# Second pass of a two-pass kernel: ScalarE scales the router's logits tile by tile, the reciprocal-root chain has 12 operations and begins between the gating halves, and z is taken in even steps

## The chip, the cores and the metric

The kernel runs on one core of one Trainium2 chip. The metric is the device time of one execution in microseconds (us); lower is better. TensorE multiplies matrices into PSUM, VectorE and ScalarE compute elementwise and can read PSUM, GpSimd computes elementwise in SBUF only, and SyncE issues most transfers. Each engine works through its own instructions in order; semaphores tie them together.

## The reference, cut to what matters

`x` has shape 1 x 512 x 512 x 128. Everything is float32.

```
xn  = ln(x)                                     # over the 128 channels, eps 1e-6
a   = sigmoid((xn @ Wa1 + ba1) * (xn @ Wa2 + ba2))   # 16 channels
b   = sigmoid((xn @ Wb1 + bb1) * (xn @ Wb2 + bb2))
g   = sigmoid(xn @ Wg + bg)                     # 128 channels
z   = einsum('bikc,bkjc->bijc', a, b)           # 16 products of 512 x 512
y   = x + g * (ln(z, ln2_g, ln2_b) @ Wz + bz)
t   = y flattened to (1, 512*512, 128)
u   = ln(t)                                     # eps 1e-5
logits = u @ gate_w.T + gate_b                  # 64 experts
probs  = softmax(logits, over all tokens); take the 8 best tokens of each expert
pooled = sum of the chosen u, weighted; two-layer gelu network for each expert
out = t + the experts' outputs, weighted and added at the chosen tokens
```

The token index and the expert are thus found by a maximum over all 262,144 tokens. Each token's logits must be divided by that token's standard deviation before tokens are compared.

## The kernel before, in words

The 512 x 512 tokens are cut into 256 groups: 128 rows (the partitions) by 8 columns, called 8 tiles of 128 x 128. Pass one (`phase1`) goes through the groups once: it takes the statistics of x on VectorE (`bn_stats`), makes the scale by a chain of small operations on 128 x 16 numbers (two groups at a time; `norm_op`, `root_op`), scales on GpSimd, transposes and projects on TensorE, and writes `g` to DRAM and a and b to SBUF and DRAM.

Pass two (`phase2`, the engines' `body2`) goes through the 256 groups again, one step n for a group, eight steps (u = 0 to 7) in the body of a loop. Each engine's part of step n treats a different group, so that they work side by side:

- TensorE: the transposes of y of group n-1 (L1372, called T), the logits of group n-2 (L1379, W, eight products that the trace lists as 16), the product with Wz for group n+1 (L1351, H), in even steps the four products of one z step (L1338), in every fourth step the turning of zn (L1344), and at the end the transposes of the logits of group n-3 (L1408, LT) into PSUM bank 6.
- ScalarE: the copy of the transposed y of group n-1 out of PSUM (L711, to yT, one buffer, so it waits for the W that read the last one: `since(act, l_psum, n - 1)`), the negated maximum of group n-4 (L716) and Exp in place in bank 6 for the sum of the softmax (L720), and in odd steps the square of z (L686).
- VectorE: the product with the gate g in two halves (L999), the 8 greatest logits of group n-4 (L1007), the scaling of the logits of group n-3 by the reciprocal deviation (L1016), the places of the greatest (L1021), in odd steps z out of PSUM (L932), the statistics of y (L1029, 8 a group), and in even steps the root chain for the two groups n-2 and n-1 (`root2_op`, L795 to L790), whose small operations stand between the statistics, since each needs the one before it.
- GpSimd: y = x + gated product, in two halves (L584 after the first half of the gate, L586 after the second), z's sums and zn.

The order on each engine is the order of the code; nothing is planned by a program. TensorE's last act in a step waits for ScalarE: `pe.wait_ge(logit_ready, m + 1)` and `since(pe, exp_done, m)` stand ahead of L1408, because bank 6 must be free of the Exp of the group before. VectorE's greatest logits wait for L1408 in turn (`lt_psum`), and Exp waits for both `max_done` and `cand_done` of VectorE. T waits for the sum y (`y_ready`), H for the gate of the group before (`gated`). Nineteen of the 128 z steps are made before the loop; every 16th pair of steps also closes the statistics of z for the next block (`finish`, `zfin_op`).

The lines of the functions follow.

Of the kernel before, what the change touches and what calls it, by code (L numbers as in the profile page):

```python
# [22 lines left out]
ROOT_CZ = math.sqrt(CZ)  # L23

SEED = 0x5F1FFFF9
SEED_GAIN = 0.703952253
SEED_STEP = 2.38924456
STEP_GAIN = 0.375 * SEED_GAIN
ROOT_UNIT = 1.0 / (ROOT_CZ * STEP_GAIN) ** 2
UNIT = 1.0 / STEP_GAIN ** 2  # L30

GT = 8
HT = GT // 2
# [5 lines left out]
NX1 = 8  # L39
NX = 4  # L40

CH1 = 15
CH2 = 13
CH3 = 13


def since(eng, sem, value):
# [5 lines left out]
def build(nc, x, Wa1, ba1, Wa2, ba2, Wb1, bb1, Wb2, bb2, ln2_g, ln2_b, Wg, bg, Wz, bz,  # L53
# [31 lines left out]
    with ctx:  # L85
# [545 lines left out]
        def _(act):  # L631
# [66 lines left out]
            def body2(r, h, rr):  # L698
                for u in range(U2):
                    n = r * U2 + u  # L700
                    if h == NSLAB - 1:
                        if u == 0:
                            act.wait_ge(z_psum, NZ)
                        for i in range(E // GS):
                            e = (r - h * (GS // U2)) * (U2 * E // GS) + u * (E // GS) + i
                            act.dma_start(w_sb[:, e], weight1[e, 0:CZ, :]).then_inc(w1_in, 16)
                    k = n - 1
                    if valid(k):
                        act.wait_ge(y_psum, n)
                        since(act, l_psum, n - 1)  # L710
                        A.activation(yT, psum[:, 2:4, :], ACT.Copy).then_inc(yt_ready, 1)  # L711
                    m, v = n - 4, (u - 4) % U2
                    if valid(m):
                        b, s = v // 4, v % 4
                        act.wait_ge(max_done, m + 1)
                        A.activation(negmax[:, v % 2], cand[:, b, s, 0:1], ACT.Copy, scale=-1.0).then_inc(neg_max, 1)  # L716
                        act.wait_ge(neg_max, m + 1)
                        act.wait_ge(cand_done, m + 1)
                        act.sem_inc(act_gate, 1)
                        A.activation(psum[:, 6, :], psum[:, 6, :], ACT.Exp, bias=negmax[:, v % 2],  # L720
                                     accum_out=cand[:, b, s, K:K + 1]).then_inc(exp_done, 1)
                    if valid(m) and v % 4 == 3:
                        act.wait_ge(exp_done, m + 1)
                        act.sem_inc(act_gate, 1)
                        at = slice(m - 3, m + 1) if isinstance(m, int) else bass.ds(m - 3, 4)
                        act.dma_start(cand_dram[:, at, :], cand[:, b]).then_inc(cand_stored[b], 16)
                        act.dma_start(place_dram[:, at, :], place[:, b]).then_inc(cand_stored[b], 16)
                    step = z_step(r, h, rr, u - 1) if u % 2 == 1 else None
                    if step:
                        square(*step, (u // 2 + NPRE) % 2)  # L730
                    if u % ZB == 1 and valid(n) and turns(r, h, rr, u):
                        move_znt(7, (u // ZB + 1) % 2, r * (U2 // ZB) + u // ZB + 1)
# [14 lines left out]
        def _(dve):  # L747
# [21 lines left out]
                V.tensor_scalar(w_z[:, j, :], wz_fold, z_mask[:, j:j + 1], None, ALU.mult)  # L769
            V.drain().then_inc(weights_ready, 1)  # L770

            def root_op(i, v, y, t):

                if i == 0:
                    return V.tensor_scalar(t.bitcast(I32), v.bitcast(I32), 1, None, ALU.arith_shift_right)
                if i == 1:
                    return V.tensor_scalar(y.bitcast(I32), t.bitcast(I32), -1.0, float(SEED), ALU.mult, ALU.add)
                if i == 2:
                    return V.tensor_tensor(t, y, y, ALU.mult)
                if i == 3:  # L780
                    return V.scalar_tensor_tensor(t, t, -1.0, v, ALU.mult, ALU.mult)
                if i == 4:
                    return V.scalar_tensor_tensor(y, t, SEED_STEP, y, ALU.add, ALU.mult)
                if i == 5:
                    return V.tensor_tensor(t, y, y, ALU.mult)
                if i == 6:
                    return V.scalar_tensor_tensor(t, t, SEED_GAIN ** 2, v, ALU.mult, ALU.mult)
                if i == 7:
                    return V.scalar_tensor_tensor(t, t, -10.0 / 3.0, t, ALU.add, ALU.mult)
                return V.scalar_tensor_tensor(y, t, 5.0, y, ALU.add, ALU.mult)  # L790

            def spread_op(i, st, tmp, eps):

# [9 lines left out]
            def norm_op(i, r, u, par, base):  # L803

                st, y, shift = st1[:, par], norm1[:, par, 0], norm1[:, par, 1]
                if i < 2:
                    spread_op(i, st, tmp1, EPS_C).then_inc(chain1, 1)
                elif i == 2:
                    V.tensor_tensor(tmp1[:, 2], st[:, :, 1], st[:, :, 4], ALU.add).then_inc(chain1, 1)
                elif i < 5:  # L810
                    dve.wait_ge(chain1, base + i)
                    dve.sem_inc(dve_gate, 1)
                    spread_op(i - 1, st, tmp1, EPS_C).then_inc(chain1, 1)
                elif i < 14:
                    dve.wait_ge(chain1, base + i)
                    dve.sem_inc(dve_gate, 1)
                    root_op(i - 5, tmp1[:, 1], y, tmp1[:, 3]).then_inc(chain1, 1)
                elif i == 14:
                    dve.wait_ge(chain1, base + i)
                    dve.sem_inc(dve_gate, 1)  # L820
                    V.scalar_tensor_tensor(tmp1[:, 2], tmp1[:, 2], -0.5, y, ALU.mult, ALU.mult).then_inc(chain1, 1)
                else:
                    dve.wait_ge(chain1, base + i)
                    dve.sem_inc(dve_gate, 1)
                    V.tensor_scalar(shift, tmp1[:, 2], 1.0, None, ALU.add).then_inc(norm_ready, 1)  # L825

            def body1(r):
                for u in range(U1):
# [46 lines left out]
                    stats(1)  # L875
                    if even:
                        chain(4)
                    else:
                        chain(15)
                    stats(2)  # L880
                    if even:
                        chain(5)
# [52 lines left out]
            def zfin_op(i, slab):  # L935
# [14 lines left out]
                elif i == 3:  # L950
                    V.tensor_tensor(z_var, z_var, z_tmp, ALU.add).then_inc(zfin_done, 1)
                else:
                    root_op(i - 4, z_var, z_scale, z_tmp).then_inc(zfin_done, 1)

            for zi in range(C):
                take_z(zi, 0, zi, 7 - zi % 2)
# [2 lines left out]
            for zi in range(C, NPRE):  # L959
                take_z(zi, 1, zi % C, 7 - zi % 2)  # L960

            def root2_op(i, par, base):

                st = st2[:, par]
                if i > 1:
                    dve.wait_ge(chain2, base + i)
                    dve.sem_inc(dve_gate, 1)
                if i < 4:
                    spread_op(i, st, tmp2, EPS_T).then_inc(chain2, 1)
                else:  # L970
                    root_op(i - 4, tmp2[:, 1], yroot[:, par], tmp2[:, 2]).then_inc(chain2, 1)

            def body2(r, h, rr):
                for u in range(U2):
# [7 lines left out]
                    def chain(*ops):  # L982
                        if chains:
                            for i in ops:
                                root2_op(i, cpar, cbase)

                    def finish(*ops):
                        if fin:
# [3 lines left out]
                    if valid(n):  # L992
# [1 line left out]
                        dve.wait_ge(h_psum, n + 1)  # L994
                        dve.wait_ge(g_loaded[s], (r * (U2 // NX) + u // NX + 1) * 16)
                        dve.sem_inc(dve_gate, 1)
                        for half, done in enumerate((gated_low, gated)):
                            tiles = yg[:, s, half * HT:(half + 1) * HT].rearrange("p t c -> p (t c)")
                            V.tensor_tensor(tiles, psum[:, half, :], tiles, ALU.mult).then_inc(done, 1)  # L999
                    m, v = n - 4, (u - 4) % U2  # L1000
                    b, s = v // 4, v % 4
                    if valid(m):
# [2 lines left out]
                            since(dve, cand_stored[b], chunk_of(r, u, 4) * 32)  # L1005
                        dve.sem_inc(dve_gate, 1)
                        V.max(out=cand[:, b, s, 0:K], in_=psum[:, 6, :]).then_inc(max_done, 1)  # L1007
                    k, w = n - 3, (u - 3) % U2
                    if valid(k):
                        dve.wait_ge(l_psum, k + 1)  # L1010
                        since(dve, lt_psum, k)
                        dve.sem_inc(dve_gate, 1)
                        dve.wait_ge(chain2, (r * (U2 // 2) + (u - 3) // 2 + 1) * CH2)
                        dve.sem_inc(dve_gate, 1)
                        root = yroot[:, w // 2 % 2, w % 2 * GT:(w % 2 + 1) * GT]
                        V.tensor_tensor(logit, psum[:, 4 + w % 2, :].rearrange("p (t e) -> p t e", e=E),  # L1016
                                        root.unsqueeze(2).to_broadcast([P, GT, E]), ALU.mult).then_inc(logit_ready, 1)
                    if valid(m):
                        dve.wait_ge(max_done, m + 1)
                        dve.sem_inc(dve_gate, 1)  # L1020
                        V.max_index(out=place[:, b, s], in_max=cand[:, b, s, 0:K], in_values=psum[:, 6, :]).then_inc(cand_done, 1)  # L1021
                    step = z_step(r, h, rr, u - 1) if u % 2 == 1 else None
                    if step:
                        take_z(*step, 7)
                    bn = valid(n)

                    def stats(t):
# [2 lines left out]
                            if t == GT - 1:  # L1030
                                last.then_inc(ybn_done, 1)

                    if chains:
                        dve.wait_ge(ybn_done, 2 * p + 2)
                        dve.sem_inc(dve_gate, 1)
                        chain(0, 1)
                    if bn:
                        dve.wait_ge(y_ready, n + 1)
                    if u == 2:
# [36 lines left out]
                    chain(9)  # L1076
                    if u == 2:
                        finish(5)
                    if u == 3:
                        finish(12)  # L1080
                    chain(10)
                    chain(11)
                    chain(12)

            phase2(dve, body2)

# [407 lines left out]
```

## Time and profile before

| what | value |
|---|---|
| median of 3 runs | 3085.29 us (3081.78 to 3092.1) |
| the profiled execution | 3084.8 us, its span 3083.1 us |
| TensorE busy | 2505.4 us, 81% |
| VectorE busy | 2589.4 us, 84% |
| GpSimd busy | 1748.8 us, 57% |
| ScalarE busy | 1354.6 us, 44% |
| mean granted clock of TensorE | 0.944 of full speed |

Busy shares are means over two passes and a tail with different limits, so they do not say which engine sets the time in a pass. The parts below therefore look at stretches, and inside a stretch at single steps.

### The profile page before, as it was taken

To read this page: it belongs to the slowest core of one execution; us is meant where nothing else is said; L and a number is where in the kernel's file an instruction comes from. 1 tells how busy PE (TensorE), PEld (TensorE's weight loads), DVE (VectorE), ACT (ScalarE), POOL (GpSimd) and SP (SyncE) were. 2 spreads that over 40 slices of the span, in tenths; PEclk is the share of its full clock that TensorE was granted. 3 is DMA by queue.
4 is the path that set the end of the run, shared out by engine and by line. 5 is a ranking of instruction groups with operands and counts; after the bars stand their busy time and mean duration, and the time that the engine had idled before them with its cause. 6 is when DMAs were issued, how large, how long until landed. Compare 5 with 4: busy or idle time off the path is not lost. (4 is left out here: it accounts for less than half of the span.)

```text
span 3083.1 us, 75376 instructions
## 1 busy us (share of the span) xinstructions
PE 2505.4 (81%) x16595; PEld 2079.9 (67%) x16595; DVE 2589.4 (84%) x10539; ACT 1354.6 (44%) x3008; POOL 1748.8 (57%) x2714
## 2 busy tenths in 40 slices
PE   5888888888888886788988888888888888877726
PEld 4777777777777775576776767667767666756514
DVE  6888888888888882699999998898999999998951
ACT  3766666666666663233333333333333333333310
POOL 4766666666666663565555555555555555544420
PEclk9999999999999998899999999999999989898957
DMA  4888888878887774687887877777777767788806
GB/s 157 256 253 247 254 248 247 253 248 251 247 250 251 250 243 148 204 280 257 272 279 255 278 270 247 242 255 260 267 257 270 264 237 269 258 289 319 319 31 222
DMA packets 276120, 763.25 MB, mean 248 GB/s; under 512 B 45563, under 2 KB 78781, under 8 KB 275645
## 3 DMA queue, kind: packets, MB, share of 16 engines
q1 hardware_dynamic: 246844, 739.94, 72.3%
q10 hardware_dynamic: 28416, 19.09, 2.1%
q8 instruction: 104, 1.70, 0.2%
q14 instruction: 244, 1.99, 0.2%
q0 software_dynamic: 512, 0.53, 0.1%
HBM read 471.74 MB, written 287.70 MB: 246 GB/s over the span
## 5 line engine op out<-in xcount | busy, mean ns | idle before, releaser
L518 POOL TENSOR_SCALAR arena<-arena 128x128 f32<-128x128 f32 x1792 | 776.3, 449 | 391.5 <-DVE arena L825 391.5
L1309 PE MATMUL psum<-w_all,arena 128*128 128x192 f32 x4096 | 913.4, 328 | 0.1
L1306 PE MATMUL psum<-ident,arena 128*128 128x128 f32 x2048 | 566.9, 277 | 180.5 <-DVE arena L849 159.9
L584 POOL TENSOR_TENSOR arena<-arena 128x512 f32<-128x512 f32 x256 | 324.3, 1267 | 679.0 <-DVE arena L999 450.3
L1309 PEld LDWEIGHTS psum<-w_all,arena 128*128 128x128 f32 x4096 | 627.8, 194 | 36.2 <-ACT arena L660 0.4
L711 ACT ACTIVATE arena<-psum 128x1024 f32<-128x1024 f32 x256 | 261.9, 1023 | 885.6 <-PE psum L1379 876.5
L855 DVE BATCH_NORM_STATS2 arena<-arena 128x6 f32<-128x128 f32 x2048 | 532.8, 282 | 1.7
L1029 DVE BATCH_NORM_STATS2 arena<-arena 128x6 f32<-128x128 f32 x2048 | 505.2, 282 | 11.2 <-POOL arena L586 8.9
L1379 PE MATMUL psum<-w_exp,arena 128*128 128x64 f32 x4096 | 510.0, 280 | 0.0
L1379 PEld LDWEIGHTS psum<-w_exp,arena 128*128 128x128 f32 x4096 | 504.9, 201 | 0.0
L652 ACT ACTIVATE arena<-psum 128x512 f32<-128x512 f32 x512 | 305.8, 597 | 357.5 <-PE psum L1309 351.9
L1306 PEld LDWEIGHTS psum<-ident,arena 128*128 128x128 f32 x2048 | 288.1, 141 | 253.8 <-issue 181.0
L1351 PE MATMUL psum<-w_z,arena 64*128 64x512 f32 x1024 | 307.0, 678 | 64.4 <-DVE arena L999 62.8
L999 DVE TENSOR_TENSOR arena<-psum,arena 128x512 f32<-128x512 f32 x512 | 328.0, 683 | 30.5 <-issue 17.1
L586 POOL TENSOR_TENSOR arena<-arena 128x512 f32<-128x512 f32 x256 | 324.0, 1266 | 0.0
L660 ACT ACTIVATE arena<-psum 128x512 f32<-128x512 f32 x512 | 310.2, 606 | 23.7 <-PE psum L1306 23.7
L1408 PE MATMUL psum<-ident,arena 128*128 128x128 f32 x1024 | 171.7, 294 | 155.1 <-ACT psum L720 155.0
L1372 PE MATMUL psum<-ident,arena 128*128 128x128 f32 x2048 | 293.7, 291 | 1.2 <-POOL arena L586 1.2
L1338 PEld LDWEIGHTS psum<-b_flat,arena 128*128 128x128 f32 x1024 | 193.2, 199 | 149.8 <-issue 116.6
L1408 PEld LDWEIGHTS psum<-ident,arena 128*128 128x128 f32 x1024 | 125.6, 150 | 248.8 <-issue 238.3
L1338 PE MATMUL psum<-b_flat,arena 128*128 (+1 forms) x1024 | 266.6, 406 | 31.8 <-DMA arena<-aT_dram 26.0
L1372 PEld LDWEIGHTS psum<-ident,arena 128*128 128x128 f32 x2048 | 256.1, 152 | 4.8 <-POOL arena L586 2.3
(187 smaller groups left out, 3123.2 us busy)
## 6 DMA issues: line engine op xcount, KB each, us to landing
arena<-in_x_dram SPq DMA_DIRECT2D x512, 512.0 KB, 4.5
gate_dram<-arena SPq DMA_DIRECT2D x256, 512.0 KB, 4.8
arena<-gate_dram SPq DMA_DIRECT2D x256, 512.0 KB, 5.8
out_dram<-arena SPq DMA_DIRECT2D x256, 512.0 KB, 3.1
arena<-aT_dram SPq DMA_DIRECT2D x128, 256.0 KB, 5.2
aT_dram<-arena SPq DMA_DIRECT2D x64, 256.0 KB, 3.1
b_flat<-in_L_ffn_weight_dram ACTq DMA_DIRECT2D x64, 256.0 KB, 5.5
b_flat<-in_L_ffn_weight_dram SPq DMA_DIRECT2D x32, 512.0 KB, 11.3
```

What stands on the lines that cost most here:

```text
L518: norm = G.tensor_scalar(x_in[:, s, t], x_in[:, s, t], norm1[:, par, 0, i + t:i + t + 1], norm1[:, par, 1, i + t:i + t + 1], ALU.mult, ALU ...
L584: G.tensor_tensor(yg[:, s, 0:HT], yg[:, s, 0:HT], xg[:, s, 0:HT], ALU.add)
L586: G.tensor_tensor(yg[:, s, HT:GT], yg[:, s, HT:GT], xg[:, s, HT:GT], ALU.add).then_inc(y_ready, 1)
L660: A.activation(xT1[:, half], psum[:, half, :], ACT.Copy).then_inc(xt_ready, 1)
L855: last = V.bn_stats(st1[:, u // 2 % 2, u % 2 * GT + t], x_in[:, u % NX1, t])
L999: V.tensor_tensor(tiles, psum[:, half, :], tiles, ALU.mult).then_inc(done, 1)
L1029: last = V.bn_stats(st2[:, u // 2 % 2, u % 2 * GT + t], yg[:, u % NX, t])
L1306: xt = PE.transpose(psum[:, half, t * P:(t + 1) * P], x_in[:, u % NX1, half * HT + t], ident[:, :])
L1309: pr = PE.matmul(psum[:, 2 + 2 * half + t // 2, at:at + 4 * C + CZ], xT1[:, half, t * P:(t + 1) * P], w_all[:, :], start=True, stop=True)
L1338: last = PE.matmul(psum[:, bank, 0:SLAB], at_in[:, slot, k], ba_all[:, k, c, z_cols(slab)], start=(k == 0), stop=(k == KB - 1))
L1372: last = PE.transpose(psum[:, 2 + t // HT, t % HT * P:(t % HT + 1) * P], yg[:, v % NX, t], ident[:, :])
L1379: last = PE.matmul(psum[:, 4 + v % 2, t * E:(t + 1) * E], yT[:, t * P:(t + 1) * P], w_exp[:, :], start=True, stop=True)
```

## The change

The eight tiles' logits of a group are scaled on ScalarE, one ACTIVATE Copy with a per-partition scale for each tile, instead of one VectorE product for the group. It stands after the copy of yT and ahead of the negated maximum and Exp, and signals `logit_ready`. The reciprocal root is computed by 8 operations instead of 9 (other constants), so the chains have 14 (pass one: CH1) and 12 operations (CH2, CH3); the root takes one more scratch row (q). In pass two the first two operations of a pair's chain stand between the two gate halves of an even step, the last one between the gate halves of the odd step behind it. z is taken out of PSUM late in the even step in which it is made, not in the odd step behind it. The chain's sixth operation, which overwrites the root's rows, waits for ScalarE to have read them.

```diff
-CH1 = 15
-CH2 = 13
-CH3 = 13
+CH1 = 14
+CH2 = 12
+CH3 = 12
...
# ScalarE, body2, behind the copy to yT
+                    k, w = n - 3, (u - 3) % U2
+                    if valid(k):
+                        act.wait_ge(l_psum, k + 1)
+                        since(act, lt_psum, k)
+                        act.sem_inc(act_gate, 1)
+                        act.wait_ge(chain2, (r * (U2 // 2) + (u - 3) // 2 + 1) * CH2)
+                        act.sem_inc(act_gate, 1)
+                        for t in range(GT):
+                            at = w % 2 * GT + t
+                            last = A.activation(logit[:, t], psum[:, 4 + w % 2, t * E:(t + 1) * E], ACT.Copy,
+                                                scale=yroot[:, w // 2 % 2, at:at + 1])
+                        last.then_inc(logit_ready, 1)
...
# VectorE, root_op
-            def root_op(i, v, y, t):
+            def root_op(i, v, y, t, q):
...
                 if i == 3:
-                    return V.scalar_tensor_tensor(t, t, -1.0, v, ALU.mult, ALU.mult)
+                    return V.tensor_tensor(t, t, v, ALU.mult)
                 if i == 4:
-                    return V.scalar_tensor_tensor(y, t, SEED_STEP, y, ALU.add, ALU.mult)
+                    return V.scalar_tensor_tensor(q, t, ROOT_A[0], t, ALU.add, ALU.mult)
                 if i == 5:
-                    return V.tensor_tensor(t, y, y, ALU.mult)
+                    return V.scalar_tensor_tensor(t, t, ROOT_B[0], t, ALU.add, ALU.mult)
                 if i == 6:
-                    return V.scalar_tensor_tensor(t, t, SEED_GAIN ** 2, v, ALU.mult, ALU.mult)
-                if i == 7:
-                    return V.scalar_tensor_tensor(t, t, -10.0 / 3.0, t, ALU.add, ALU.mult)
-                return V.scalar_tensor_tensor(y, t, 5.0, y, ALU.add, ALU.mult)
+                    return V.scalar_tensor_tensor(y, q, ROOT_A[1], y, ALU.add, ALU.mult)
+                return V.scalar_tensor_tensor(y, t, ROOT_B[1], y, ALU.add, ALU.mult)
...
# VectorE, root2_op
+                if i == 5:
+                    since(dve, logit_ready, groups)
+                    dve.sem_inc(dve_gate, 1)
...
# VectorE, body2
-                        for half, done in enumerate((gated_low, gated)):
-                            tiles = yg[:, s, half * HT:(half + 1) * HT].rearrange("p t c -> p (t c)")
-                            V.tensor_tensor(tiles, psum[:, half, :], tiles, ALU.mult).then_inc(done, 1)
+                        tiles = yg[:, s, 0:HT].rearrange("p t c -> p (t c)")
+                        V.tensor_tensor(tiles, psum[:, 0, :], tiles, ALU.mult).then_inc(gated_low, 1)
+                    if chains:
+                        dve.wait_ge(ybn_done, 2 * p + 2)
+                        dve.sem_inc(dve_gate, 1)
+                        chain(0, 1)
+                    chain_last()
+                    if valid(n):
+                        tiles = yg[:, s, HT:GT].rearrange("p t c -> p (t c)")
+                        V.tensor_tensor(tiles, psum[:, 1, :], tiles, ALU.mult).then_inc(gated, 1)
...
-                    k, w = n - 3, (u - 3) % U2
-                    if valid(k):
...
-                        V.tensor_tensor(logit, psum[:, 4 + w % 2, :].rearrange("p (t e) -> p t e", e=E),
-                                        root.unsqueeze(2).to_broadcast([P, GT, E]), ALU.mult).then_inc(logit_ready, 1)
...
-                    step = z_step(r, h, rr, u - 1) if u % 2 == 1 else None
-                    if step:
-                        take_z(*step, 7)
...
                     chain(9)
...
-                    if u == 3:
-                        finish(12)
+                    step = z_step(r, h, rr, u) if u % 2 == 0 and bn else None
+                    if step:
+                        take_z(*step, 7)
                     chain(10)
-                    chain(11)
-                    chain(12)
```

In pass one an odd step loses the last of its three chain operations (`chain(15)`).

ScalarE in two steps of pass two before: L711 is the copy to yT, L716 the negated maximum, L720 Exp, L686 the square of z, L690 the copy of the turned zn; the names in brackets are the semaphores waited for.

```order
L711 ACTIVATE arena<-psum 128x1024 [waits l_psum,y_psum]
L716 ACTIVATE arena<-arena 128x1 [waits max_done]
L720 ACTIVATE psum,arena<-psum,arena 128x512 [waits neg_max,cand_done]
L686 ACTIVATE arena<-b_flat 128x256 [waits z_ready,z_summed]
L690 ACTIVATE arena<-psum 128x512 [waits znt_psum]
```

And the same place now, where L721 is a scaling, L728 the negated maximum and L732 Exp:

```order
L711 ACTIVATE arena<-psum 128x1024 [waits l_psum,y_psum]
L721 ACTIVATE arena<-psum,arena 128x64 [waits l_psum,lt_psum,chain2]
L721 ACTIVATE arena<-psum,arena 128x64 x7
L728 ACTIVATE arena<-arena 128x1 [waits max_done]
L732 ACTIVATE psum,arena<-psum,arena 128x512 [waits neg_max,cand_done]
L686 ACTIVATE arena<-b_flat 128x256 [waits z_ready,z_summed]
L690 ACTIVATE arena<-psum 128x512 [waits znt_psum]
```

Eight instructions stand between the copy to yT and Exp that were not there, and the first of them waits for VectorE's chain.

VectorE in an even step of pass two before, from the gate halves (L999) to the first statistics (L1029): L1007 and L1021 find the greatest logits and their places, L1016 scales, L795 and L797 open the root chain.

```order
L999 TENSOR_TENSOR arena<-psum,arena 128x512 [waits h_psum,g_loaded2]
L999 TENSOR_TENSOR arena<-psum,arena 128x512
L1007 MAX arena<-psum 128x8 [waits lt_psum]
L1016 TENSOR_TENSOR arena<-psum,arena 128x512 [waits l_psum,lt_psum,chain2]
L1021 MAX_INDEX arena<-arena,psum 128x8 [waits max_done]
L795 TENSOR_TENSOR arena<-arena 128x16 [waits ybn_done]
L797 SCALAR_TENSOR_TENSOR arena<-arena 128x16
L1029 BN_STATS arena<-arena 128x6 [waits y_ready]
```

Now, with the gate halves at L1015 and L1023, the chain's opening at L805 and L807, the statistics at L1040:

```order
L1015 TENSOR_TENSOR arena<-psum,arena 128x512 [waits h_psum,g_loaded2]
L805 TENSOR_TENSOR arena<-arena 128x16 [waits ybn_done]
L807 SCALAR_TENSOR_TENSOR arena<-arena 128x16
L1023 TENSOR_TENSOR arena<-psum,arena 128x512
L1031 MAX arena<-psum 128x8 [waits lt_psum]
L1035 MAX_INDEX arena<-arena,psum 128x8 [waits max_done]
L1040 BN_STATS arena<-arena 128x6 [waits y_ready]
```

The scaling is gone from VectorE and the chain's opening has moved ahead of the second gate half.

VectorE from the end of an even step into the odd one now: L940 takes z, L800 is the chain's last operation.

```order
L1040 BN_STATS arena<-arena 128x6
L797 SCALAR_TENSOR_TENSOR arena<-arena 128x16 [waits chain2]
L940 TENSOR_TENSOR b_flat<-psum,b_flat 128x256 [waits z_psum,z_ready]
L799 SCALAR_TENSOR_TENSOR arena<-arena 128x16 [waits chain2]
L1015 TENSOR_TENSOR arena<-psum,arena 128x512 [waits h_psum,g_loaded3]
L800 SCALAR_TENSOR_TENSOR arena<-arena 128x16 [waits chain2]
L1023 TENSOR_TENSOR arena<-psum,arena 128x512
```

Taking z stands between two chain operations of the even step; the last chain operation stands between the odd step's gate halves.

## Rows read from the trace of the kernel before

**Rows 1.** Stretch: us, busy of PE, PEld, DVE, ACT, POOL, clock, DMA, GB/s.

```profile
1263.00:2925.00 1662.00, 1415.07 (x9248) 1132.97 (x9249) 1536.88 (x5406) 553.97 (x1174) 916.37 (x848) 0.94 0.78 269
```

**Rows 2.** Stretch, gate products (L999) alone: us, DVE busy, clock, DMA, GB/s.

```profile
1263.00:2925.00 1662.00, 326.73 (x510) 0.94 0.78 269
```

**Rows 3.** Timeline: start, us, engine, line, what; TensorE's and ScalarE's circle.

```profile
2019.43 1.04 PE L1372 MATMUL psum<-ident,arena 128*128 128x128 f32 x8
2020.30 1.90 PE L1379 MATMUL psum<-w_exp,arena 128*128 128x64 f32 x16
...
2022.13 1.13 PE L1351 MATMUL psum<-w_z,arena 64*128 64x512 f32 x4
...
2022.30 1.02 ACT L711 ACTIVATE arena<-psum 128x1024 f32<-128x1024 f32 x1 [3.98 <-PE psum L1379]
...
2023.22 0.19 ACT L716 ACTIVATE arena<-arena 128x1 f32<-128x1 f32 x1
...
2023.57 0.66 ACT L720 ACTIVATE psum<-psum,arena 128x512 f32<-128x512 f32 x1
...
2024.49 0.63 PE L1408 MATMUL psum<-ident,arena 128*128 128x128 f32 x4 [0.64 <-ACT psum L720]
...
2024.95 1.04 PE L1372 MATMUL psum<-ident,arena 128*128 128x128 f32 x8
...
2028.71 2.00 PE L1338 MATMUL psum<-b_flat,arena 128*128 x8
...
2030.98 1.04 PE L1372 MATMUL psum<-ident,arena 128*128 128x128 f32 x8
```

**Rows 4.** Timeline, VectorE's walk through an odd and an even step.

```profile
2019.22 1.29 DVE L999 TENSOR_TENSOR arena<-psum,arena 128x512 f32<-128x512 f32 x2
...
2021.03 0.67 DVE L1016 TENSOR_TENSOR arena<-psum,arena 128x512 f32<-128x512 f32 x1
...
2024.18 1.27 DVE L999 TENSOR_TENSOR arena<-psum,arena 128x512 f32<-128x512 f32 x2
...
2026.84 1.26 POOL L586 TENSOR_TENSOR arena<-arena 128x512 f32<-128x512 f32 x1
...
2027.24 0.92 DVE L795 TENSOR_TENSOR arena<-arena 128x16 f32<-128x16 f32 x1
...
2028.07 0.17 DVE L797 SCALAR_TENSOR_TENSOR arena<-arena 128x16 f32<-128x16 f32 x1
...
2031.86 0.69 DVE L999 TENSOR_TENSOR arena<-psum,arena 128x512 f32<-128x512 f32 x1
```

**Rows 5.** Waits: engine, line, waited for; us, times, longest.

```profile
PE psum L1408 <- ACT psum L720: 155.0, 114, 3.9
```

**Rows 6.** Groups by line: count, busy us, mean ns, idle before.

```profile
L652 ACT ACTIVATE arena<-psum 128x512 f32<-128x512 f32 x512 | 305.8, 597 | 357.5 <-PE psum L1309 351.9
...
L655 ACT ACTIVATE arena<-psum 128x128 f32<-128x128 f32 x512 | 139.6, 273 | 0.0
```

**Rows 7.** Timeline of the tail, ScalarE; L743 has a pointer as bias.

```profile
2980.90 0.20 ACT L742 ACTIVATE arena<-arena 64x2 f32<-64x2 f32 x1 [16.73 <-DVEq L1178]
2981.01 0.29 ACT L743 ACTIVATE arena<-arena 64x8 f32<-64x8 f32 x1
```

**Rows 8.** Timeline, TensorE's stand ahead of LT and what followed.

```profile
1936.42 0.88 PE L1408 MATMUL psum<-ident,arena 128*128 128x128 f32 x4 [3.94 <-ACT psum L720]
...
2011.29 0.68 PE L1408 MATMUL psum<-ident,arena 128*128 128x128 f32 x4 [1.73 <-ACT psum L720]
...
2011.77 1.91 PE L1372 MATMUL psum<-ident,arena 128*128 128x128 f32 x8
...
2015.79 0.39 PE L1379 MATMUL psum<-w_exp,arena 128*128 128x64 f32 x2
```

**Rows 9.** Stretches behind them, TensorE: us, busy, clock, DMA, GB/s.

```profile
2011.80:2015.10 3.30, 3.30 (x19) 0.50 0.97 296
1936.70:1940.00 3.30, 3.30 (x19) 0.50 0.24 97
```

**Rows 10.** Timeline of pass one, VectorE.

```profile
708.31 0.29 DVE L849 TENSOR_TENSOR arena<-psum,arena 128x128 f32<-128x128 f32 x1 [0.73 <-ACT arena L655]
```

More of the change, by code:

```diff
@@ L25 @@
 SEED = 0x5F1FFFF9
[L26 to L30, printed above, removed]
+ROOT_GAIN = 0.76283453
+ROOT_A = (-2.0 * 1.68908173, 1.68908173 ** 2 + 0.69757253 ** 2)
+ROOT_B = (-2.0 * 0.35966216, 0.35966216 ** 2 + 0.97660152 ** 2)
+ROOT_UNIT = 1.0 / (ROOT_CZ * ROOT_GAIN) ** 2
+UNIT = 1.0 / ROOT_GAIN ** 2
 GT = 8
@@ L813, in norm_op @@
                     spread_op(i - 1, st, tmp1, EPS_C).then_inc(chain1, 1)
-                elif i < 14:
+                elif i < 13:
                     dve.wait_ge(chain1, base + i)
                     dve.sem_inc(dve_gate, 1)
-                    root_op(i - 5, tmp1[:, 1], y, tmp1[:, 3]).then_inc(chain1, 1)
-                elif i == 14:
+                    root_op(i - 5, tmp1[:, 1], y, tmp1[:, 3], tmp1[:, 0]).then_inc(chain1, 1)
+                elif i == 13:
                     dve.wait_ge(chain1, base + i)
@@ L877, in body1 @@
                         chain(4)
-                    else:
-                        chain(15)
                     stats(2)
@@ L952, in zfin_op @@
                 else:
-                    root_op(i - 4, z_var, z_scale, z_tmp).then_inc(zfin_done, 1)
+                    root_op(i - 4, z_var, z_scale, z_tmp, z_sq[:, 1]).then_inc(zfin_done, 1)
             for zi in range(C):
@@ L960, in _, with root2_op @@
                 take_z(zi, 1, zi % C, 7 - zi % 2)
-            def root2_op(i, par, base):
+            def root2_op(i, par, base, groups=0):
                 st = st2[:, par]
@@ L970, in root2_op @@
                 else:
-                    root_op(i - 4, tmp2[:, 1], yroot[:, par], tmp2[:, 2]).then_inc(chain2, 1)
+                    root_op(i - 4, tmp2[:, 1], yroot[:, par], tmp2[:, 2], tmp2[:, 3]).then_inc(chain2, 1)
             def body2(r, h, rr):
@@ L984, in chain, with chain_last @@
                             for i in ops:
-                                root2_op(i, cpar, cbase)
+                                root2_op(i, cpar, cbase, 2 * p - 2)
+                    def chain_last():
+                        done = r * (U2 // 2) + (u - 3) // 2
+                        if not even and valid(done, NPAIR):
+                            root2_op(CH2 - 1, (u - 3) // 2 % 2, done * CH2)
                     def finish(*ops):
@@ L1007, in body2 @@
                         V.max(out=cand[:, b, s, 0:K], in_=psum[:, 6, :]).then_inc(max_done, 1)
-                    k, w = n - 3, (u - 3) % U2
-                    if valid(k):
[L1010 to L1015, printed above, removed]
-                        V.tensor_tensor(logit, psum[:, 4 + w % 2, :].rearrange("p (t e) -> p t e", e=E),
-                                        root.unsqueeze(2).to_broadcast([P, GT, E]), ALU.mult).then_inc(logit_ready, 1)
                     if valid(m):
@@ L1031, in stats @@
                                 last.then_inc(ybn_done, 1)
[L1033 to L1036, printed above, removed]
                     if bn:
```

## The prediction

> **What bounds the kernel now.** I read the stretches first, then one pair of groups in the timeline, then the waits. The change touches pass two most; its loop runs from 1263 to 2925 us [rows 1]. There the VectorE products with the gate (two a group) number 510 in 1662 us [rows 2], so 255 groups or 127.5 pairs, and a pair takes 1662 / 127.5 = 13.04 us.
>
> VectorE is busy 1537 of those 1662 us, 92% [rows 1], which invites the conclusion that it alone sets the time. A pair shows more. On VectorE an odd group begins at 2019.22 and the next even one at 2024.18, after 4.96 us; that one lasts until 2031.86, 7.68 us, because the root chain stands in it: 12.64 us with hardly a gap [rows 4]. TensorE's own rounds are close behind. From the transposes of y at 2019.43 to those at 2024.95 is 5.52 us, to those at 2030.98 another 6.03 us [rows 3].
>
> The 5.52 us round matters most, because it is a closed circle through ScalarE. In one round: transposes of y (call them T), 16 logits matmul passes (W) that end at 2022.20, ScalarE's copy of yT at 2022.30 (it has one buffer, so it waits for W), the negated maximum at 2023.22, Exp at 2023.57, the transposes of the logits (LT) at 2024.49, and T of the next group at 2024.95, which stand behind LT in TensorE's order [rows 3]. LT cannot start before Exp, since both use one PSUM bank. The waits say the same: TensorE waited 114 times for that Exp, 155 us in all [rows 5]. This circle is already as long as an odd round and only half a microsecond shorter than an even one. It has no room.
>
> **The change part by part.** *Eight scalings on ScalarE.* In each round they are put between the copy of yT and the negated maximum. That is inside the circle. All that VectorE is relieved of lies outside it.
>
> How long is one? No row shows a 128x64 copy from PSUM whose scale is a pointer, so I bound it. Copies of 128x512 and 128x128 take 597 and 273 ns [rows 6], 0.84 ns an element, so 64 elements would take 0.22 us; the copy to yT, 1.02 us long, is followed by the next instruction after 0.92 us (2022.30 to 2023.22) [rows 3], an overlap of 0.10. That leaves 0.12 us from one to the next, the lower end, with a pointer free. In the tail an Exp of 64x2 takes 0.20 us and one of 64x8 whose bias is a pointer 0.29 us [rows 7]; 56 more elements make 0.34 us, the upper end if nothing overlapped. With the overlap it is 0.24 us; from the 0.66 us of the 128x512 Exp, also with a pointer [rows 3], less 448 elements (0.38) and the overlap, 0.18 us. I take 0.21 us, between these two nearest rows: 8 x 0.21 = 1.68 us a round, with ends of 1.0 and 2.7 us.
>
> The Trainium skill (ScalarE: Activation LUTs, What ACT_TABLE_LOAD costs) gives 186 ns and 0.833 ns per element for an instruction, about 93 ns more for a pointer and an overlap of about 93 ns: an estimate of 0.24 us each and 1.9 us a round. The same page (Rules for kernel authors) says that a multiplication belongs on VectorE; here it speaks against the change. No run here yet shows such an instruction.
>
> So the circle grows from 5.52 to 5.52 + 1.68 = 7.20 us in the odd round. The even round has the same circle and now it, not TensorE's 6.03 us, is the longer. A pair without disturbance: 14.40 us. The first scaling also waits for the chain of its pair (`chain2`), and behind it on ScalarE stand the negated maximum and Exp, for which LT and then T wait. I cost that at nothing: ScalarE comes to it 3.8 us into a round (2023.22 against 2019.43), and the chain's last operation stands 0.7 us into VectorE's odd step, which by the walk below is ahead of ScalarE. Without that lead each 1 us of delay would cost 1 us a pair, 128 us in all.
>
> *The clock.* LT began 5.06 us after T, and the product for the gate (H) before it ended at 2023.26, 3.83 us after T [rows 3]. With 1.68 us more, TensorE stands idle from 3.83 to 6.74, that is 2.9 us in an odd round (2.2 where zn is turned in it). In an even round z's matmuls follow H and end 5.76 us after T (2028.71 + 2.00 against 2024.95) [rows 3], so 1.0 us is left. What such a stand does is in the rows: after TensorE stood 1.73 and 3.94 us before LT [rows 8], the granted clock of the stretch behind it was 0.50 both times, the lower level of 1.2 GHz [rows 9]. T then took 1.91 instead of 1.04 us, and W ended 4.41 us after T began (2011.77 to 2016.18) instead of 2.77 [rows 3, 8]: 1.64 us more, in the circle. Not every stand of 1.7 us ends so, but 2.9 us lies well between the two, so I count a fall in nearly every odd round, 1.5 us a pair. A pair: 14.40 + 1.5 = 15.9 us.
>
> The last 18 pairs or so have no z matmuls (19 of 128 z steps are taken ahead), so their even rounds stand idle as long as the odd ones: another 18 x 1.5 = 27 us.
>
> *VectorE's savings.* Gone are 256 scalings of at most 0.67 us, one of 13 chain operations a pair, and most of the wait of the chain's first operation, which took 0.92 us (2027.24) while GpSimd's addition ran from 2026.84 to 2028.10 [rows 4]; an unhindered chain operation takes 0.17. Together 1.3 + 0.2 + 0.75 = 2.2 us a pair, so VectorE's walk falls from 12.64 to some 10.4 us, or about 11.5 with the wait for GpSimd's additions, which now come later than the walk. That is under 14.4: nothing of it shows. The first two chain operations between the gate halves can delay the second half by one addition of GpSimd, 1.26 us [rows 4]; the circle leaves nearly 3 us a pair for that. Taking z in the even group makes VectorE wait for z's matmuls at 5.8 us of the round, again within the slack. The sevenfold closing chain between blocks, 12 operations instead of 13, is covered too.
>
> *Pass one.* Its chain also loses one operation, in the odd group, where VectorE already waits 0.73 us for ScalarE (708.31) [rows 10]. One operation less stands ahead of the scale, so it is ready some 0.3 us earlier (the product there takes 0.29). Between 0 and 0.3 x 127 = 38 us may be gained; I take 10, since that engine's wait shows that it isn't VectorE alone that holds this pass.
>
> **The sum.** Steady loop: 127.5 x 15.9 = 2027 us instead of 1662, +365; pairs without z +27; pass one -10. That is +382 us on the profiled execution's 3084.8 us, which is 0.5 us under the median of the three: 3467 us.
>
> **The rivals.** *The clock holds.* Were the falls no more than today's, a pair would be 14.4 + 0.4 = 14.8 us (0.4 is 13.04 less the undisturbed 12.64): +224 - 10, or 3299 us. Against it stand the two idle stretches, both followed by a stretch at 0.50. *Cheap scalings.* At 0.12 us each the circle is 6.48 us, the idle time still 2.2 us, and a pair with falls 14.4 us: +174 + 27 - 10, or 3276 us. *No overlap.* At 0.34 us the circle is 8.24 us, a pair 18.0: +632 + 27 - 10, or 3734 us. *The circle doesn't decide, and VectorE's relief shows (faster).* Place: LT's wait for Exp. If scaling and Exp kept within TensorE's 6.03 us round, a pair would be 12.06 plus the same 0.4, 12.46 us: -74 - 10, or 3001 us. VectorE's 92% speaks for it, the 114 waits against it. It decides from 8 scalings under 0.5 us, 0.06 us each, below the pitch of a copy without a pointer. Between it and the cheap scalings lies a small band of no change.
>
> **How the numbers follow.** My forecast 0.66, the clock holds 0.13, cheap scalings 0.06, no overlap 0.07, faster 0.06, no change 0.02. About 0.3%, 9 us, is what a measurement of this kernel can tell. Slower is the sum of the first four, 0.92. The forecast's own range, with 0.19 to 0.24 us a scaling and falls in two of three to all odd rounds, is 3370 to 3560. To hold 8 in 10 it goes to 3260 below, past the held clock and the cheap scalings, and 3600 above.
>
> **What would show it.** Right: the eight scalings begin 0.2 us apart and end just before the negated maximum; T to T is near 7.2 us where the clock is 1.00; LT waits for ScalarE's Exp in nearly every round, several hundred microseconds in all; the granted clock of the loop falls from 0.94 to 0.85 or so; VectorE's busy share drops under 80% and its waits are for z and for LT. Wrong: a T-to-T of 6 us, LT waiting for something else, or VectorE still without gaps.

## The result, and the profile after

The changed kernel took 3511.11 us (median of 4 runs, 3492.51 to 3534.49) against 3086.93 us before: 1.138 times as long, 95% interval 1.131 to 1.145. The forecast was 3467 us. The profiled execution, the slowest of the four, has a span of 3532.8 us, 450 us more than that of before. Where they lie is read first from the stretches. The first of them is the loop of pass two (us; busy of PE, PEld, DVE, ACT, POOL; granted clock, DMA share, GB/s), the second its last part, which has no z matmuls:

```profile
1261.00:3363.00 2102.00, 1693.46 (x9232) 1340.24 (x9228) 1348.61 (x5019) 958.65 (x3182) 920.59 (x849) 0.80 0.63 212
...
3044.00:3363.00 319.00, 250.60 (x1125) 198.69 (x1124) 174.25 (x664) 125.49 (x420) 102.17 (x84) 0.60 0.64 217
```

The same stretches with the first gate half alone (L1015, one a group):

```profile
1261.00:3363.00 2102.00, 174.27 (x255) 0.80 0.63 212
...
3044.00:3363.00 319.00, 23.52 (x34) 0.60 0.64 217
```

The loop takes 2102 us where it took 1662 [rows 1]: 440 of the 450 us. 255 groups make 16.49 us a pair instead of 13.04 [rows 2]. VectorE is busy 64% of the loop and no longer 92%; the granted clock is 0.80 and no longer 0.94. The clock has two levels, 1.00 (2.4 GHz) and 0.50 (1.2 GHz); so 0.80 means that 40% of the loop ran at the lower one, and 0.94 that 12% did.

The circle, in the timeline of an odd round (start, us, engine, line; L1378 is T, L1385 W, L1357 H, L711 the copy to yT, L721 the scalings, L728 the negated maximum, L732 Exp, L1414 LT), and the beginning of the even round behind it:

```profile
2022.12 1.04 PE L1378 MATMUL psum<-ident,arena 128*128 128x128 f32 x8
...
2023.00 1.90 PE L1385 MATMUL psum<-w_exp,arena 128*128 128x64 f32 x16
...
2024.82 1.13 PE L1357 MATMUL psum<-w_z,arena 64*128 64x512 f32 x4
2025.00 1.02 ACT L711 ACTIVATE arena<-psum 128x1024 f32<-128x1024 f32 x1 [3.48 <-PE psum L1385]
...
2025.92 1.74 ACT L721 ACTIVATE arena<-psum,arena 128x64 f32<-128x64 f32 x8
...
2027.49 0.26 ACT L728 ACTIVATE arena<-arena 128x1 f32<-128x1 f32 x1
...
2027.90 0.66 ACT L732 ACTIVATE psum<-psum,arena 128x512 f32<-128x512 f32 x1
...
2028.83 0.63 PE L1414 MATMUL psum<-ident,arena 128*128 128x128 f32 x4 [2.87 <-ACT psum L732]
...
2029.29 1.35 PE L1378 MATMUL psum<-ident,arena 128*128 128x128 f32 x8
...
2030.44 3.51 PE L1385 MATMUL psum<-w_exp,arena 128*128 128x64 f32 x16
...
2033.88 2.08 PE L1357 MATMUL psum<-w_z,arena 64*128 64x512 f32 x4
```

T to T is 7.17 us where it was 5.52 [rows 3]. The scalings begin where the negated maximum began, 0.92 us after the copy, and it now comes 1.57 us later. TensorE stands idle for 2.87 us ahead of LT. Behind that stand T takes 1.35 us instead of 1.04 and W 3.51 instead of 1.90; the granted clock of the odd round and of the stretch behind it (us, PE busy, clock, DMA share, GB/s):

```profile
2022.10:2028.80 6.70, 3.85 (x30) 1.00 0.58 194
...
2030.50:2033.80 3.30, 3.30 (x17) 0.50 1.05 372
```

The even round then lasts from 2029.29 until T at 2038.53, 9.24 us, though LT hardly waits in it; the next one, with a stand of 2.28 us, is 7.17 us again (L1344 is z's product here, the other lines are as above):

```profile
2035.88 2.38 PE L1344 MATMUL psum<-b_flat,arena 128*128 x8
2038.10 0.60 PE L1414 MATMUL psum<-ident,arena 128*128 128x128 f32 x4
2038.53 1.04 PE L1378 MATMUL psum<-ident,arena 128*128 128x128 f32 x8
...
2045.23 0.63 PE L1414 MATMUL psum<-ident,arena 128*128 128x128 f32 x4 [2.28 <-ACT psum L732]
2045.70 1.04 PE L1378 MATMUL psum<-ident,arena 128*128 128x128 f32 x8
```

The waits of the whole execution (us in total, times, longest), where LT's wait for Exp was 155.0 us in 114 times [rows 5]:

```profile
PE psum L1414 <- ACT psum L732: 414.8, 201, 3.9
...
DVE b_flat L940 <- PE psum L1344: 329.6, 101, 6.5
...
DVE arena L1031 <- PE psum L1414: 184.3, 133, 6.5
...
DVE arena L1040 <- POOL arena L586: 109.2, 162, 2.8
```

VectorE's time was not saved but turned into waits: for z's matmuls (L940), for LT (L1031) and for GpSimd's additions (L1040).

### The profile page after: what moved, and what is told of

Read it like the earlier page. It is cut to its first block and busy times, and to the rows that moved or that the text cites. A ratio compares the mean times of both kernels' runs of the same rounds, so it can differ in the third digit from the quotient of the medians.

```text
span 3532.8 us, 76656 instructions
## 1 busy us (share of the span) xinstructions
PE 2790.9 (79%) x16595; PEld 2294.6 (65%) x16595; DVE 2396.8 (68%) x10019; ACT 1768.6 (50%) x5056; POOL 1765.8 (50%) x2714
## 3 DMA queue, kind: packets, MB, share of 16 engines
q14 instruction: 217, 1.78, 0.2%
## 5 line engine op out<-in xcount | busy, mean ns | idle before, releaser
L518 POOL TENSOR_SCALAR arena<-arena 128x128 f32<-128x128 f32 x1792 | 790.3, 460 | 377.4 <-DVE arena L835 377.4
L711 ACT ACTIVATE arena<-psum 128x1024 f32<-128x1024 f32 x256 | 262.2, 1024 | 1051.2 <-PE psum L1385 1044.5
L1312 PE MATMUL psum<-ident,arena 128*128 128x128 f32 x2048 | 566.9, 277 | 180.4 <-DVE arena L859 167.1
L1385 PEld LDWEIGHTS psum<-w_exp,arena 128*128 128x128 f32 x4096 | 629.4, 242 | 0.0
L1385 PE MATMUL psum<-w_exp,arena 128*128 128x64 f32 x4096 | 629.2, 321 | 0.0
L1040 DVE BATCH_NORM_STATS2 arena<-arena 128x6 f32<-128x128 f32 x2048 | 504.7, 282 | 114.7 <-POOL arena L586 109.2
L1414 PE MATMUL psum<-ident,arena 128*128 128x128 f32 x1024 | 193.0, 320 | 415.8 <-ACT psum L732 414.8
L1414 PEld LDWEIGHTS psum<-ident,arena 128*128 128x128 f32 x1024 | 137.9, 166 | 545.0 <-issue 538.2
L1312 PEld LDWEIGHTS psum<-ident,arena 128*128 128x128 f32 x2048 | 288.3, 141 | 253.4 <-issue 196.9
L721 ACT ACTIVATE arena<-psum,arena 128x64 f32<-128x64 f32 x2048 | 446.5, 338 | 2.9 <-issue 1.4
L1357 PE MATMUL psum<-w_z,arena 64*128 64x512 f32 x1024 | 364.0, 794 | 6.6 <-DVE arena L1023 5.3
L1344 PEld LDWEIGHTS psum<-b_flat,arena 128*128 128x128 f32 x1024 | 225.9, 232 | 192.5 <-issue 146.5
L1344 PE MATMUL psum<-b_flat,arena 128*128 (+1 forms) x1024 | 317.8, 464 | 31.1 <-DMA arena<-aT_dram 26.1
L1378 PE MATMUL psum<-ident,arena 128*128 128x128 f32 x2048 | 336.7, 319 | 0.4 <-POOL arena L586 0.3
L1031 DVE MAX8 arena<-psum 128x8 f32<-128x512 f32 x256 | 178.0, 695 | 184.7 <-PE psum L1414 184.3
```

The source lines that it names most:

```text
L518: norm = G.tensor_scalar(x_in[:, s, t], x_in[:, s, t], norm1[:, par, 0, i + t:i + t + 1], norm1[:, par, 1, i + t:i + t + 1], ALU.mult, ALU ...
L721: last = A.activation(logit[:, t], psum[:, 4 + w % 2, t * E:(t + 1) * E], ACT.Copy, scale=yroot[:, w // 2 % 2, at:at + 1])
L1040: last = V.bn_stats(st2[:, u // 2 % 2, u % 2 * GT + t], yg[:, u % NX, t])
L1312: xt = PE.transpose(psum[:, half, t * P:(t + 1) * P], x_in[:, u % NX1, half * HT + t], ident[:, :])
L1344: last = PE.matmul(psum[:, bank, 0:SLAB], at_in[:, slot, k], ba_all[:, k, c, z_cols(slab)], start=(k == 0), stop=(k == KB - 1))
L1357: last = PE.matmul(psum[:, half, :], znT[rows, u // ZB % 2, u % ZB], w_z[rows, :, :].rearrange("p t c -> p (t c)"), start=True, stop=True)
```

## The experiments

The theory: the eight scalings lengthen the circle T, W, yT, Exp, LT, T, and the stand that they make on TensorE lets its clock fall, which lengthens the next round again. Rivals: the scalings cost the same wherever they stand; the other parts of the change (z in even steps, the chain between the gate halves) are what is slow; the long even rounds have another cause than the clock.

**e1_ahead: the scalings ahead of the copy to yT.**

```diff
-  # ScalarE: copy to yT (n-1); eight scalings (n-3); negated maximum, Exp (n-4)
+  # ScalarE: eight scalings (n-3); copy to yT (n-1); negated maximum, Exp (n-4)
```

> The changed kernel with one block moved: the eight scalings stand ahead of ScalarE's copy to yT instead of behind it. Theory (the circle): there they fill ScalarE's wait for W (3.5 us in the changed kernel), so the circle T, W, yT, Exp, LT, T is 5.5 us again; rounds of 5.5 to 6.1 us, a pair of 12.0 to 12.4 us, TensorE's stand ahead of LT back under 2 us and a granted clock of at least 0.92 in the loop, 2950 to 3020 us. Rival (the eight instructions cost what they cost wherever they stand, as ScalarE's work): rounds stay near 7.2 us and the time above 3400 us. Second rival (z in the even step and the chain between the gate halves hold VectorE up): the time stays above 3250 us, with VectorE's waits for z and LT as long as before.

3094.76 us (10 runs), 1.0045 of before (1.0017 to 1.0074). The place was worth 416 us, which speaks against the first two rivals, but the number was missed by 75 us. The timeline of an odd round (L716 is a scaling here, L723 the copy to yT):

```profile
2030.38 1.90 PE L1385 MATMUL psum<-w_exp,arena 128*128 128x64 f32 x16
...
2031.39 0.17 DVE L800 SCALAR_TENSOR_TENSOR arena<-arena 128x16 f32<-128x16 f32 x1
...
2031.67 1.74 ACT L716 ACTIVATE arena<-psum,arena 128x64 f32<-128x64 f32 x8 [3.29 <-DVE arena L800]
...
2033.26 1.07 ACT L723 ACTIVATE arena<-psum 128x1024 f32<-128x1024 f32 x1
```

In odd steps the scalings waited for the chain's last operation (L800), which the change has put between the gate halves; the copy to yT stood behind them and came 0.98 us after the end of W (2032.28). The expectation had filled ScalarE's wait without asking when the chain is done.

**e2_vector: the scaling back on VectorE, the rest of the change kept.**

```diff
-  # ScalarE: eight A.activation(logit[:, t], ..., scale=yroot[...])
+  # VectorE, behind the greatest logits: V.tensor_tensor(logit, psum, root, mult)
```

> The changed kernel with the scaling back on VectorE, one product for a group as before; the 12-operation chain, its place and z in even steps are kept. Theory (the circle): a pair of 12.0 to 12.7 us, as VectorE's walk loses 0.2 us of chain and up to 0.75 us of wait for GpSimd's port against 12.64 before, and the circle is 5.5 us; 2950 to 3060 us. Rival (the other parts are what makes it slower): above 3250 us.

3037.95 us, 0.9858 of before (0.9835 to 0.988): as expected. The one block on ScalarE made the change slow; with the rest alone the kernel is 1.4% faster than before. Its loop, first gate half alone, is 12.75 us a pair:

```profile
1257.00:2883.00 1626.00, 173.99 (x255) 0.95 0.79 275
```

**e3_busy: work for TensorE in the stand.**

```diff
+                    if (u % 2 == 1 or not z_step(r, h, rr, u)) and valid(n - 1):
+                        pe.wait_ge(yt_ready, n)
+                        for t in range(GT + 2):   # the first ten products of W again, into banks 2 and 3
+                            PE.matmul(...)
```

> The changed kernel with ten more products on TensorE in the stand of the odd steps (and of even steps without z): the first ten of W again, into the banks of T that ScalarE has just copied; nothing reads them. Theory (the circle's length, and the clock on top): the circle stays 7.17 us, but the granted clock goes back to 0.95 or more and a pair to 14.4 to 14.8 us, 3240 to 3310 us: adding work makes it 200 us faster. Rival (the clock is a symptom, the even rounds of 9 to 11 us wait for something else): 3480 us or more.

3256.17 us (2 runs), 1.0568 of before (1.0539 to 1.0597): 255 us faster than the changed kernel, with ten more products in each odd step and in each even step without z. The loop and the round show why (L1412 are the added products, L1419 is LT):

```profile
1256.00:3087.00 1831.00, 174.28 (x255) 1.00 0.72 244
```

```profile
2023.20 1.04 PE L1378 MATMUL psum<-ident,arena 128*128 128x128 f32 x8
...
2027.15 2.44 PE L1412 MATMUL psum<-w_exp,arena 128*128 128x64 f32 x20
...
2029.90 0.63 PE L1419 MATMUL psum<-ident,arena 128*128 128x128 f32 x4 [0.31 <-ACT psum L732]
...
2030.37 1.04 PE L1378 MATMUL psum<-ident,arena 128*128 128x128 f32 x8
```

The odd round is still 7.17 us, so the circle is untouched; the clock is 1.00 and a pair 1831 / 127.5 = 14.36 us. That splits the loss: 16.49 - 14.36 = 2.13 us a pair, 271 us in all, go when the clock is whole, and 14.36 - 13.04 = 1.32 us, 168 us, stay. The circle itself costs more than these 1.32 us, because the 13.04 us of before hold falls of the clock too. In the trace of before, 71 of 105 pairs of rounds with z have no time at the lower level, and they take 12.0 us in the mean. So the circle adds 2.3 us a pair, and the falls cost 1.0 us before and 2.1 us after the change. The changed kernel's own pairs without time at the lower level, 25 of 105, take 14.3 us, as in e3. The rival that the long even rounds wait for something else falls.

**e4_four: four scalings of two tiles.**

```diff
-                        for t in range(GT):
+                        for t in range(0, GT, 2):   # one ACTIVATE of 128x128 for two tiles
```

> The changed kernel with four scalings of two tiles (128x128) instead of eight of one, so the second tile of each two is scaled by the first one's factor: part of the computation is changed. Theory (the circle): 4 x 0.26 instead of 8 x 0.20 us, an undisturbed round of 6.5 to 6.6 us instead of 7.17; the stand in odd steps is 2.2 us, so the clock still falls; 3230 to 3350 us. Rival (it is the place or the wait for the chain, not the number): as the changed kernel, 3450 to 3530 us.

3231.39 us (2 runs), 1.0487 of before (1.0424 to 1.055), just at the lower end: the number of scalings counts. The loop is 1792 us, 14.05 us a pair:

```profile
1259.00:3051.00 1792.00, 174.30 (x255) 0.92 0.73 249
```

Its clock is between those of the two kernels, and so is TensorE's wait for Exp ahead of LT: 320.7 us, against 155.0 before and 414.8 in the changed kernel.

**e5_vector_busy: e2 with four more products in odd steps** (as in e3, but four, into bank 2).

> The kernel with the scaling back on VectorE (e2_vector, 3038 us), and four more products on TensorE after H in odd steps and in steps without z, which nothing reads (0.9 us of a stand of 1.7). Theory (short stands still cost falls of the clock there: 29 falls, 150 us of the loop at 0.50): fewer than 10 falls and a granted clock of 0.98, a pair of 12.4 instead of 12.75 us, 2980 to 3010 us. Rival (what is gained by the clock is lost as the four products push LT back): 3030 us or more.

3024.88 us, 0.9789 of before (0.9766 to 0.9811). Faster than e2, but only by 13 us (21 us by the two ratios to before) of the 28 or more expected. The stands of a tuned round cost less than I had taken.

**e6_ahead_chain: e1 with the chain ended in the even step.**

```diff
-                    chain_last()          # odd step, between the gate halves
...
                     chain(10)             # even step, behind z
+                    chain(11)
```

> The scalings ahead of the copy to yT (e1_ahead, 3095 us) and the chain's last operation at the end of the even step, not between the odd step's gate halves. Theory (in e1 the odd step's scalings waited for that operation, 401 us in all, and the copy to yT behind them came a microsecond late): that wait falls under 250 us, an undisturbed pair from 12.47 to 11.9 to 12.1 us, 3010 to 3050 us. Rival (the scalings ahead of yT cost their 1.7 us a round in any case): 3080 us or more.

3105.69 us (10 runs), 1.0047 of before (1.0028 to 1.0065): missed, no better than e1, and in the rival's range. The wait for the chain was 381.5 us after 401.3. One even step of its timeline shows what had taken the place of the gate half (L1338 is z, L940 takes it):

```profile
2001.34 3.65 PE L1338 MATMUL psum<-b_flat,arena 128*128 x8
...
2005.45 0.42 DVE L940 TENSOR_TENSOR b_flat<-psum,b_flat 128x256 f32 x1 [2.72 <-PE psum L1338]
...
2006.11 0.18 DVE L800 SCALAR_TENSOR_TENSOR arena<-arena 128x16 f32<-128x16 f32 x1 [0.15 <-DVE arena L799]
...
2006.42 1.75 ACT L716 ACTIVATE arena<-psum,arena 128x64 f32<-128x64 f32 x8 [4.94 <-DVE arena L800]
```

VectorE waited for z's matmuls, which ran at the lower clock there, with the chain's last operations behind it, and ScalarE with the scalings, yT and Exp behind those. VectorE waited so 36 times in e6, 60.8 us in all. So z's place was tried next (e9).

**e7_ahead_busy: e6 with the four products of e5.**

> e6_ahead_chain with the same four products on TensorE as e5_vector_busy. Theory (circle and clock both mended): as e6 less the clock's part, 30 to 60 us below e6, 2960 to 3010 us. Rival (the odd round's circle is the limit, not the clock): within 15 us of e6.

3097.49 us (10 runs), 1.0027 of before (1.0005 to 1.0049): 8 us from e6, with intervals that overlap. The rival's number came, but its reason isn't shown: the granted clock of the loop rose only from 0.93 to 0.94, so the clock was hardly mended. TensorE still stood idle ahead of H, waiting for VectorE's second gate half (L1016), for 95.7 us after 94.9 in e6; what the falls that are left follow was not tried.

**e8_vector_z: e2 with z taken in odd steps, as before the change.**

```diff
-                    step = z_step(r, h, rr, u) if u % 2 == 0 and bn else None   # late in the even step
+                    step = z_step(r, h, rr, u - 1) if u % 2 == 1 else None      # behind max_index
```

> e2_vector (3038 us) with z taken in odd steps, as in the kernel before. Theory (taking z early saves VectorE nothing, as the same product stands there either way, but frees the bank for turning zn sooner): within 0.7% of e2, 3025 to 3060 us. Rival (e2's gain over the kernel before, 45 us, is mostly z's place): 3070 us or more.

3003.88 us, 0.9719 of before (0.9699 to 0.9739): the fastest but for e10, from which it can't be told. Both expectations were wrong: z's new place had cost 34 us (43 us by the two ratios to before), and taking it back gains. What remains of the change there, the shorter chains and the places of the chain's first two and last operations between the gate halves, is 2.8% faster than before. The loop is 1578 us for 256 groups, 12.33 us a pair:

```profile
1261.00:2839.00 1578.00, 174.37 (x256) 0.97 0.82 283
```

**e9_ahead_z: e6 with z in odd steps** (the edit of e8).

> e6_ahead_chain (scalings ahead of the copy to yT, the chain ended in the even step, 3106 us) with z taken in odd steps again. Theory (in e6 VectorE waited for z's matmuls ahead of the chain's last operations, and the scalings, the copy to yT and Exp waited behind them): the odd scalings' wait for the chain falls from 382 us to under 200, a pair from 13.17 to 12.1 to 12.4 us, 2965 to 3005 us, at or below e8_vector_z (3004 us). Rival (scalings on ScalarE cost a microsecond in the odd round wherever they stand): 3070 us or more.

3031.29 us, 0.983 of before (0.9803 to 0.9857): 74 us below e6, so z's place was most of what held e6, but 27 us above e8, between the range of the theory and that of the rival. The odd scalings still waited 318.1 us for the chain. Scaling on ScalarE works beside the circle but gains nothing over VectorE.

**e10_vector_z_busy and e11_ahead_z_busy: e8 and e9 with the four products.**

> e8_vector_z (scaling on VectorE, z in odd steps, 3004 us) with the four more products on TensorE of e5_vector_busy. Theory (the clock): e5 gained 13 us over e2 by them, as falls went from 29 to 11; here there are 19 to begin with, so 5 to 15 us, 2988 to 3000 us. Rival (no room is left for them): 3004 us or more.

> e9_ahead_z with the four more products. Theory: 5 to 20 us below e9, about 2970 us, with under 15 falls. Rival: as e9.

2999.39 us, 0.9728 (0.9701 to 0.9756), and 3030.88 us, 0.9829 (0.9803 to 0.9855): neither can be told from e8 and e9. Inconclusive for e10, a miss for e11.

**e12_after_z: the changed kernel with z in odd steps.**

> The changed kernel with z taken in odd steps again and nothing else. Theory (the circle through the scalings sets each round, and VectorE's wait for z lies in its slack): within 1.5% of the changed kernel, 3460 to 3540 us. Rival (the even rounds of 9 to 11 us are made longer by z's wait, as in e2 against e8): under 3440 us.

3485.98 us, 1.1324 of before (1.1275 to 1.1372): as expected, with an interval that overlaps the changed kernel's. VectorE's wait for z's matmuls fell from 329.6 to 33.2 us, and its wait for LT rose from 184.3 to 404.0: in the slow circle one wait takes the place of the other. No cost of z's place can be told here, but the medians are 25 us apart, and the intervals leave room for the 34 us that it cost once the circle was gone (e2 against e8).

## Why the prediction was right, step by step

- **What bounds it.** The circle was the right thing to look at, although VectorE was busy 92%. e2 alone shows it: without the eight scalings in the circle the same change is faster than before.
- **The eight scalings.** Forecast 0.21 us each, 1.68 us a round, 7.20 us. Measured: the negated maximum 1.57 us later, 0.20 us each, 7.17 us. An instruction lasts 338 ns in the mean (0.34 was the upper end without overlap), and the next begins 0.20 us after it began, so the overlap is there. By the figures of the Trainium skill (ScalarE: Activation LUTs, What ACT_TABLE_LOAD costs) the estimate was 0.24 us from one to the next, 0.04 us more than measured; the 332 ns that they make for a single instruction agree with the 338 ns.
- **The chain's wait on ScalarE, cost at nothing.** Right in the changed kernel: the scalings there begin at once behind the copy, whose wait is for W, and in the whole execution ScalarE stood 2.9 us ahead of them. It is the first thing to appear when the block is moved (e1).
- **The clock.** The mechanism was right, the term too small: 1.5 us a pair was forecast, and the pairs with z take 1783 / 110.5 = 16.14 us, 1.78 more than the 14.36 of e3. Two parts were off, against each other. A fall cost more: in the round shown 9.24 - 7.17 = 2.07 us, not 1.64. All of W ran at the lower level there, so that it ended 4.66 us after T began instead of 2.78, which makes 1.88 us; in the rest TensorE itself, with H and z slow too, was late for LT. But falls were rarer than in nearly every odd round: 80 of 105 pairs with z have time at the lower level, and the stand of 2.28 us at 2045.23 is followed by a T of 1.04 us. With the pairs without z, the time at the lower level was 40% of the loop, clock 0.80 and not 0.85 or so.
- **What the falls cost before.** The rival of the held clock took 0.4 us a pair for them, 13.04 less the 12.64 that VectorE walked in one pair. That was too small: in the trace the pairs without a fall take 12.0 us, so it was 1.0 us.
- **The pairs without z.** Forecast 1.5 us a pair more; 319 us for 17 pairs are 18.8 us, against 1783 / 110.5 = 16.1 in the rest of the loop, so 2.6 us more, at a clock of 0.60. That this is the clock too is shown by e3, where the last 37 groups take 266 us at a clock of 1.00, 14.4 us a pair as in the rest.
- **VectorE's savings.** Hidden, as forecast, and the waits are those named. That z in the even step lies within the slack fits the waits of this slow loop (e12), though a small cost isn't excluded; in a fast one it does not hold (e8).
- **Pass one.** Forecast -10 us; the first gate of pass two began at 1261.8 us and not 1263.2, so 1.4 us. This was the wrong size, within the stated bounds of 0 to 38.

## What to carry to other kernels

Before work is moved to an idle engine, follow the circle that the engine is part of, from one instruction round to itself: 44% busy says nothing where each instruction stands between two that wait for each other. In a second step ask what the new stand does to TensorE's clock; here its falls cost 2.1 us a pair, nearly as much as the 2.3 us that the longer circle itself adds. And when a block is moved out of the circle, ask of each operand when it is ready, or the wait comes back at the new place, as twice here.

## What was not expected

Ten useless products in each odd step made the changed kernel 255 us faster, 7%. A stand of TensorE of 2.3 to 2.9 us in the odd rounds, and of about 2 us in all rounds of the pairs without z, thus cost 2.1 us a pair on top of its own length, through T, W, H and z that ran at 1.2 and not 2.4 GHz afterwards. In the tuned rounds, where TensorE's wait for Exp ahead of LT is 1.3 us in the mean (193.7 us in 149 times in e2), the same cure gave 13 us (e5) or nothing that can be told (e10).

Left open: the places of the chain's operations between the gate halves and the shorter chains were not tried apart, so their shares of the 2.8% in e8 aren't known. Nor is it known what the clock's falls in e6 and e7 follow.
